# Order of VectorE's steps inside a tick: the statistics of the projection moved behind the second norm

## The chip, the cores and the metric

The kernel runs on all 8 cores of one Trainium2 chip, the same program on each. The metric is the device time of the slowest core in microseconds (us), the median of several runs. A core has TensorE (PE, with its weight loads as PEld), VectorE (DVE), ScalarE (ACT), GpSimd (POOL) and SyncE (SP), which issues the DMAs here. The engines run their own instruction streams, and only semaphores tie them together.

## The reference

The input is 128 images of 128 channels by 56 by 56. The layer adds two branches:

```
x = x + conv(ln_c(x))                    # norm over channels, then a shifted convolution
t = tokens(x)                            # per image 3136 tokens of 128 channels
t = t + scan(batchnorm(ln_t(t) @ W.T))   # y[t] = sigmoid(z[t] + y[t-1] @ V.T)
```

The batch norm's mean and variance run over all 128 x 3136 tokens, so they are known only when the last token has gone through the convolution, the second norm `ln_t` and the projection by `W`. The scan can only start then.

## The kernel before, in words

Each core owns 16 images. Since the batch norm needs all images, every core computes the first part (pass A) for all 128, as 64 pairs of images; its own 8 pairs come first, and only they are kept. Pass A takes nearly all of the time: the statistics of the last tile are taken about 2,450 us into the run. The scan over the core's own images (line 874 on VectorE) follows; the change does not touch it.

Pass A is a software pipeline written out by hand. A pair is cut into 7 tiles of 8 rows (448 tokens); one tick handles one tile at each stage, and there are 448 tiles and 476 ticks. In tick `j` each stage works on tile `j - LAG`: normalize and low part 11 (LAG_NORM), addition of the convolution 13 (LAG_CONV), second norm 25 (LAG_U), projection 27 (LAG_Z), statistics of the projection 28 (LAG_STATS). Every engine runs its own function `tick(j)` in that order, nothing is reordered at run time, and a step whose semaphore isn't there yet holds up all that is behind it on its engine. The steps of one tick:

- TensorE: spread the first and second rstd over partitions (`spread_first` lines 900 and 901, `spread_second` line 909), convolve (line 922, 18 matmuls), project both images (`project_z`, lines 932 to 938, 6 matmuls), sum up squares and values over channels (`sum_up`, lines 956, 957 and 965; for own pairs line 970 too).
- VectorE: statistics (`batch_stats`, line 757, one instruction per image), normalize (line 726), second norm (line 748), low part (line 732), add the convolution (line 740). In every second round the statistics of 14 tiles are joined (`join_stats`, line 764).
- ScalarE: squares (lines 572, 575), squares of the sum (line 587), wrap (line 594), round the normalized tile to fp16 (line 600), round the second norm's tile (line 606).
- GpSimd: join the squares and fold the channel halves (lines 338, 341), low part of the second norm (line 510).

Seven ticks make a round, one per pair. A round also makes the two norms' 1/sqrt for the next pair, a chain of small steps spread over its first three ticks (`norm_round`, line 118). I call the ticks 0 to 6 by `(j - 1) % 7`. In tick 0 ScalarE squares the sums that TensorE completed in tick 6 (lines 559 to 562), VectorE takes the variance in three steps (`norm_step` gaps 1 to 3: lines 713, 716, 719), and ScalarE takes logarithm, exponential and square (lines 611, 613, 617). Then GpSimd (line 515, tick 0), ScalarE (line 545, tick 1), GpSimd (line 504, tick 1), ScalarE (line 551, tick 2) and GpSimd (line 494, tick 2) finish a Newton step. ScalarE's step of line 545 stands ahead of everything else that ScalarE does in tick 1.

The semaphores that matter here. The second variance step also releases the bank of sums: `sum_up` of tick 0 waits for it (line 948). `project_z` of a tick writes the bank (`zbank`, one per image) that `batch_stats` of the same tick number reads out, one tile older, so TensorE waits for VectorE:

```
def project_z(t, i):
    pe.wait_ge(s_ul, t.n + 1)
    at_least(pe, s_bn, 2 * (t.n - 1) + i + 1)
```

`batch_stats` in turn waits for the projection of the tick before (line 756), `spread_first` for the low part and `convolve` for the addition of the tick before (lines 898 and 925), the low part for ScalarE's fp16 tile (line 731), and VectorE's first variance step for ScalarE's square (line 711).

Of the kernel before, what the change touches and what calls it, by code (L numbers as in the profile page):

```python
# [96 lines left out]
def at_least(eng, sem, value):  # L97

    if value > 0:
        eng.wait_ge(sem, value)  # L100
# [17 lines left out]
def norm_round(j):  # L118


    n, at = (j - LAG_SUMS) // TPI, (j - LAG_SUMS) % TPI
    return (n if 0 < n <= ROUNDS else None), at


def metaformer_layer(nc, xb, conv_w, ffn_w, ffn_v, gamma, beta, out):
# [13 lines left out]
    with ExitStack() as ctx:  # L139
# [195 lines left out]
        def join_and_fold(eng, t):  # L335

            eng.wait_ge(s_sq, t.n + 1)
            eng.tensor_tensor(sq_low[:, t.n % 2], sq_low[:, t.n % 2], sq_up, ALU.add).then_inc(s_q, 1)  # L338
            low, up = folded[:, t.pair % PLSLOTS], upper[:, t.pair % PUSLOTS].rearrange("p (r w) -> p r w", w=W)
            r = ROWS * t.g  # L340
            eng.tensor_tensor(low[:, r + 1:r + ROWS + 1, :], low[:, r + 1:r + ROWS + 1, :], up[:, r:r + ROWS, :],  # L341
                              ALU.add).then_inc(s_fold, 1)
# [314 lines left out]
        def _(dve):  # L657
# [14 lines left out]
            def projection_parts():  # L672
                for k, (dst, bank) in enumerate([(w_t, banks[2]), (v_t, banks[3]), (None, None), (wc_nat, banks[5])]):
                    dve.wait_ge(s_prep, k + 1)
                    if dst is not None:
                        dve.tensor_copy(dst[:, :], bank[:, 0:128]).then_inc(s_prepc, 1)

                dve.tensor_copy(wc_h[:, :], banks[4][:, 0:128]).then_inc(s_prepc, 1)
                dve.wait_ge(s_prepc, 4)
                dve.tensor_tensor(wc_l[:, :], banks[4][:, 0:128], wc_h[:, :], ALU.subtract).then_inc(s_prepc, 1)  # L680

            def band_parts():

                raw = banks[6][:, 0:TAPS * 128].rearrange("p (l k) -> p l k", l=TAPS)
                dve.wait_ge(s_prep, 5)
                dve.tensor_copy(cw_own[0][:, :, :], raw).then_inc(s_prepc, 1)
                dve.tensor_reduce(cw_mean[:, :], raw, mybir.AxisListType.X, ALU.add).then_inc(s_prepc, 1)
                dve.wait_ge(s_prepc, 7)  # L690
                dve.tensor_tensor(cw_own[1][:, :, :], raw, cw_own[0][:, :, :], ALU.subtract).then_inc(s_prepc, 1)
                dve.tensor_scalar(cw_mean[:, :], cw_mean[:, :], 1.0 / C, None, ALU.mult).then_inc(s_prepc, 1)
                dve.wait_ge(s_prepc, 9)
                for tap in range(TAPS):
                    dve.tensor_scalar(cw[:, tap, :], raw[:, tap, :], cw_mean[:, tap:tap + 1], None,
                                      ALU.subtract).then_inc(s_prepc, 1)
                dve.wait_ge(s_prepc, 12)
                dve.tensor_copy(cw_all[0][:, :, :], cw[:, :, :]).then_inc(s_prepc, 1)
                dve.wait_ge(s_prepc, 13)
                dve.tensor_tensor(cw_all[1][:, :, :], cw[:, :, :], cw_all[0][:, :, :], ALU.subtract).then_inc(s_prepc, 1)  # L700

            def norm_step(j, gap):

                n, tick_in = norm_round(j)
                if n is None:
                    return
                at = (tick_in, gap)
                if at == (0, 1):


                    dve.wait_ge(s_msq, n)
                    at_least(dve, s_norm, (n - 2) * NSTEPS + 2)
                    dve.tensor_tensor(var[0:64, :], sums[64:128, 0:TN], msq[0:64, n % 3], ALU.subtract).then_inc(s_sub, 1)
                elif at == (0, 2):
                    dve.wait_ge(s_sub, 2 * n - 1)
                    dve.tensor_tensor(var[32:64, :], sums[0:32, 0:TN], var[32:64, :], ALU.add).then_inc(s_sub, 1)
                elif at == (0, 3):
                    dve.wait_ge(s_sub, 2 * n)
                    dve.tensor_scalar(var[0:64, :], var[0:64, :], 0.0, epsc[:, 0:1], ALU.max, ALU.add).then_inc(s_var, 1)

            def normalize(t):

                dve.wait_ge(s_rb, t.n + 1)
                dve.wait_ge(s_fold, (t.pair + 1) * TPI)
                dve.wait_ge(s_wrapped_row, t.pair + 1)
                dve.tensor_tensor(normed(t), folded[:, t.pair % PLSLOTS, ROWS * t.g:ROWS * (t.g + 1), :],  # L726
                                  normed(t), ALU.mult).then_inc(s_xn, 1)

            def low_part(t):

                dve.wait_ge(s_xh, t.n + 1)
                dve.tensor_tensor(xhl[:, t.n % XHSLOTS, 1, :, 2:PADW], normed(t),  # L732
                                  xhl[:, t.n % XHSLOTS, 0, :, 2:PADW], ALU.subtract).then_inc(s_xl, 1)

            def add_conv(t):
                dve.wait_ge(s_conv, t.n + 1)
                if t.g in (0, XPART):
                    dve.wait_ge(s_x[t.g // XPART][t.pair % XSLOTS], 16 * (t.pair // XSLOTS + 1))
                v = xs[:, t.pair % XSLOTS, :, TN * t.g:TN * (t.g + 1)]
                dve.tensor_tensor(v, v, cbank[:, :, 0:TN], ALU.add).then_inc(s_x1, 1)  # L740

            def second_norm(t):
                dve.wait_ge(s_ru, t.n + 1)
                if t.own and t.g == 0:

                    dve.wait_ge(s_x1st, 16 * (t.pair + 1))
                v = xs[:, t.pair % XSLOTS, :, TN * t.g:TN * (t.g + 1)]
                dve.tensor_tensor(v, v, ubank[:, :, 0:TN], ALU.mult).then_inc(s_u, 1)  # L748

            def batch_stats(t):  # L750
                at = t.n % (AGG * TPI)

                if at == 0:
                    at_least(dve, s_agg, t.n // (AGG * TPI))
                for i in range(2):
                    dve.wait_ge(s_z, 2 * t.n + i + 1)
                    dve.bn_stats(zstat[:, 2 * at + i, :], zbank[i][:, 0:TN]).then_inc(s_bn, 1)  # L757

            def join_stats(t):

                if t.n % (AGG * TPI) == AGG * TPI - 1:
                    turn = t.n // (AGG * TPI)
                    dve.wait_ge(s_bn, 2 * t.n + 2)
                    dve.bn_aggr(zturn[:, turn, 1:3], zstat[:, :, :].rearrange("p n k -> p (n k)")).then_inc(s_agg, 1)

            def tick(j):
                if j < FILL:
                    join_and_fold(dve, Step(j, 0))
                if j == PREP_TICK:
                    projection_parts()  # L770
                if j == LAG_NORM - 1:
                    band_parts()
                norm_step(j, 0)
                tz, tu, tn, tc = Step(j, LAG_STATS), Step(j, LAG_U), Step(j, LAG_NORM), Step(j, LAG_CONV)
                if tz.live:
                    batch_stats(tz)
                if tn.live:
                    normalize(tn)
                norm_step(j, 1)
                if tz.live:  # L780
                    join_stats(tz)
                if tu.live:
                    second_norm(tu)
                norm_step(j, 2)
                if tn.live:
                    low_part(tn)
                norm_step(j, 3)
                if tc.live:
                    add_conv(tc)
# [25 lines left out]
            for j in range(TICKS):  # L815
                tick(j)
                if j == FIRST_SCALED:
                    scale(0)
# [308 lines left out]
```

## Time and profile before

| | us |
|---|---|
| median of 3 runs | 2825.67 (2824.45 to 2825.72) |
| the profiled execution's own time | 2839.9 |
| its span on the slowest core (core 4, mean granted clock 0.969) | 2837.8 |
| its span on core 0 (mean granted clock 0.977) | 2822.8 |
| busy on core 0: PE, DVE, ACT, POOL | 2575.0, 2341.1, 1977.7, 2199.0 |

A row of the timeline gives start, duration, engine, line, operation, tiles and, in brackets, the idle time of the engine just before it with what ended it; equal neighbours are merged (x2). The waits view lists who waited for whom, in total microseconds, times and the longest. "Granted clock" is TensorE's, as a share of 2.4 GHz. Core 0 is read below, since its clock was not held down for a long stretch as core 4's was.

### The profile page before, as it was taken

To read this page: it belongs to the slowest core of one execution; us is meant where nothing else is said; L and a number is where in the kernel's file an instruction comes from. 1 tells how busy PE (TensorE), PEld (TensorE's weight loads), DVE (VectorE), ACT (ScalarE), POOL (GpSimd) and SP (SyncE) were. 2 spreads that over 40 slices of the span, in tenths; PEclk is the share of its full clock that TensorE was granted. 3 is DMA by queue.
4 is the path that set the end of the run, shared out by engine and by line. 5 is a ranking of instruction groups with operands and counts; after the bars stand their busy time and mean duration, and the time that the engine had idled before them with its cause. 6 is when DMAs were issued, how large, how long until landed. Compare 5 with 4: busy or idle time off the path is not lost.

```text
span 2837.8 us, 51386 instructions; the slowest of 8 cores (2821.1 to 2837.8 us)
## 1 busy us (share of the span) xinstructions
PE 2597.8 (92%) x18284; PEld 1043.1 (37%) x18284; DVE 2341.1 (82%) x3492; ACT 1977.2 (70%) x3856; POOL 2198.4 (77%) x1657
## 2 busy tenths in 40 slices
PE   4999999999999999999999999999999999799996
PEld 1333333333333333333333333333333333366664
DVE  4577767888888888888888888888888889888885
ACT  3666566777777777777777777777777776466664
POOL 5577767888888888888888888888888886544444
PEclk8999988999999999999999999999999999899998
DMA  8988866666666666667766766667666652415522
GB/s 203 261 225 224 243 172 178 182 182 181 167 180 180 173 177 181 178 171 180 177 177 181 182 178 177 173 180 182 182 182 182 182 158 74 139 45 183 183 92 92
DMA packets 65095, 492.33 MB, mean 173 GB/s; under 512 B 7836, under 2 KB 9024, under 8 KB 42816
## 3 DMA queue, kind: packets, MB, share of 16 engines
q1 hardware_dynamic: 64840, 488.98, 63.5%
q8 instruction: 153, 2.51, 0.4%
q14 instruction: 102, 0.84, 0.1%
HBM read 437.27 MB, written 51.69 MB: 172 GB/s over the span
## 4 chain that ended last, share of the span: by engine, by line
PE 59%; POOL 16%; ACT 10%; issue 9%; DVE 3%; DMA 1%; SPq 1%; POOLq 0%; ACTq 0%; DVEq 0%
PE banks L922 17%; PE banks L937 13%; PE banks L956 9%; PE banks L1060 6%; POOL arena L510 4%; POOL arena L338 3%; PE banks L909 3%; PE banks L1044 3%; POOL arena L341 3%; PE banks L970 3%; POOL arena L515 2%; ACT arena L587 2%; POOL arena L504 2%; PE banks L1015 2%; POOL rstd L494 1%
## 5 line engine op out<-in xcount | busy, mean ns | idle before, releaser
L510 POOL TENSOR_TENSOR arena<-arena 128x896 f16<-128x896 f32 x448 | 856.6, 1912 | 21.0 <-ACT arena L606 20.7
L922 PE MATMUL banks<-arena,cw_all 64*128 64x448 f16 x7056 | 765.1, 360 | 43.3 <-DVE arena L740 43.3
L338 POOL TENSOR_TENSOR arena<-arena 128x448 f32<-128x448 f32 x440 | 501.3, 1139 | 354.4 <-ACT arena L575 348.1
L937 PE MATMUL banks<-arena,wc_h 128*128 128x448 f16 x1792 | 500.9, 362 | 37.8 <-POOL arena L510 36.5
L757 DVE BATCH_NORM_STATS2 arena<-banks 128x6 f32<-128x448 f32 x896 | 517.5, 618 | 5.1 <-PE banks L937 4.8
L732 DVE TENSOR_TENSOR arena<-banks,arena 128x448 f16<-128x448 f32 x448 | 278.9, 623 | 293.6 <-ACT arena L600 290.7
L341 POOL TENSOR_TENSOR arena<-arena 128x448 f32<-128x448 f32 x440 | 500.9, 1139 | 0.0
L922 PEld LDWEIGHTS banks<-arena,cw_all 64*128 64x128 f16 x7056 | 335.0, 95 | 449.7 <-issue 203.0
L740 DVE TENSOR_TENSOR arena<-arena,banks 128x896 f32<-128x896 f32 x448 | 482.6, 1077 | 7.2 <-PE banks L922 5.8
L748 DVE TENSOR_TENSOR arena<-arena,banks 128x896 f32<-128x896 f32 x448 | 482.1, 1076 | 2.6 <-PE banks L909 0.4
L572 ACT ACTIVATE arena<-arena 128x448 f32<-128x448 f32 x448 | 255.8, 571 | 326.9 <-PE banks L957 306.4
L606 ACT CAST arena<-arena 128x896 f16<-128x896 f32 x448 | 420.3, 938 | 64.3 <-DVE arena L748 63.1
L956 PE MATMUL banks<-arena,sel_pair 128*32 128x448 f32 x896 | 431.3, 564 | 22.6 <-DVE arena L341 18.9
L587 ACT ACTIVATE arena<-arena 128x896 f32<-128x896 f32 x448 | 419.7, 937 | 27.9 <-PE banks L970 14.9
L957 PE MATMUL banks<-arena,sel_pair 128*32 128x448 f32 x896 | 431.6, 564 | 0.0
L965 PE MATMUL banks<-arena,sel_one 128*32 128x448 f32 x1792 | 428.1, 556 | 0.0
L726 DVE TENSOR_TENSOR banks<-arena,banks 128x448 f32<-128x448 f32 x448 | 275.4, 615 | 75.3 <-PE banks L901 73.6
L937 PE MATMUL banks<-arena,wc_l 128*128 128x448 f16 x896 | 320.9, 358 | 0.0
L528 POOL TENSOR_TENSOR arena<-arena 128x448 f32<-128x448 f32 x112 | 151.6, 1372 | 200.1 <-ACT arena L645 200.1
L645 ACT ACTIVATE arena<-banks,vec 128x112 f32<-128x112 f32 x632 | 223.9, 354 | 114.1 <-PE banks L1060 104.0
L1060 PE MATMUL banks<-arena,v_t 128*128 128x112 f32 x1280 | 280.1, 301 | 0.4
L937 PEld LDWEIGHTS banks<-arena,wc_h 128*128 128x128 f16 x1792 | 140.6, 99 | 302.8 <-issue 139.9
(128 smaller groups left out, 3313.7 us busy)
## 6 DMA issues: line engine op xcount, KB each, us to landing
arena<-x SPq DMA_DIRECT2D x248, 784.0 KB, 9.6
arena<-x SPq DMA_DIRECT2D x64, 1792.0 KB, 8.6
arena<-x SPq DMA_DIRECT2D x64, 1344.0 KB, 8.8
x_dram<-arena SPq DMA_DIRECT2D x8, 3136.0 KB, 16.5
arena<-x_dram SPq DMA_DIRECT2D x4, 6272.0 KB, 23.1
out_x<-arena SPq DMA_DIRECT2D x4, 6272.0 KB, 20.2
arena<-x SPq DMA_DIRECT2D x8, 448.0 KB, 13.7
arena<-x SPq DMA_DIRECT2D x8, 224.0 KB, 9.3
```

The source lines that it names most:

```text
L338: eng.tensor_tensor(sq_low[:, t.n % 2], sq_low[:, t.n % 2], sq_up, ALU.add).then_inc(s_q, 1)
L341: eng.tensor_tensor(low[:, r + 1:r + ROWS + 1, :], low[:, r + 1:r + ROWS + 1, :], up[:, r:r + ROWS, :], ALU.add).then_inc(s_fold, 1)
L510: pool.tensor_tensor(ul[:, t.n % 3], xs[:, t.pair % XSLOTS, :, TN * t.g:TN * (t.g + 1)], uh[:, t.n % 3], ALU.subtract).then_inc(s_ul, 1)
L587: act.activation(x1sq[:, t.n % 2], xs[:, t.pair % XSLOTS, :, TN * t.g:TN * (t.g + 1)], ACT.Square).then_inc(s_sq1, 1)
L740: dve.tensor_tensor(v, v, cbank[:, :, 0:TN], ALU.add).then_inc(s_x1, 1)
L748: dve.tensor_tensor(v, v, ubank[:, :, 0:TN], ALU.mult).then_inc(s_u, 1)
L757: dve.bn_stats(zstat[:, 2 * at + i, :], zbank[i][:, 0:TN]).then_inc(s_bn, 1)
L922: return pe.matmul(dst, w[half, tap, :], xhl[half, t.n % XHSLOTS, a, :, tap:tap + width], start=first, stop=last)
L937: last = pe.matmul(zbank[i][:, 0:TN], w[:, :], v, start=(k == 0), stop=(k == 2))
L956: pe.matmul(bank[64:96, 0:TN], pair_row, sq_low[:, t.n % 2], start=first, stop=last)
L957: pe.matmul(bank[32:64, 0:TN], pair_row, folded[:, t.pair % PLSLOTS, ROWS * g + 1:ROWS * (g + 1) + 1, :].rearrange("p r w -> p (r w)"), st ...
L1060: pe.matmul(pre[h][n % 2][:, COLS * t:COLS * (t + 1)], v_t[:, :], y, start=False, stop=True, skip_group_check=True).then_inc(s_pre[h], 1)
```

## The change

On VectorE alone, and in pass A alone, the order inside a tick changes. Before: statistics, normalize, first variance step, join of the statistics, second norm, second variance step, low part, third variance step, addition. After: normalize, first variance step, second norm, second variance step, statistics, join of the statistics, low part, third variance step, addition. No instruction is added or removed, and no wait's value changes.

```diff
                 norm_step(j, 0)
                 tz, tu, tn, tc = Step(j, LAG_STATS), Step(j, LAG_U), Step(j, LAG_NORM), Step(j, LAG_CONV)
-                if tz.live:
-                    batch_stats(tz)
                 if tn.live:
                     normalize(tn)
                 norm_step(j, 1)
-                if tz.live:
-                    join_stats(tz)
                 if tu.live:
                     second_norm(tu)
                 norm_step(j, 2)
+                if tz.live:
+                    batch_stats(tz)
+                    join_stats(tz)
                 if tn.live:
                     low_part(tn)
                 norm_step(j, 3)
```

## Rows read from the trace of the kernel before

**Rows 1.** Waits on core 0: engine, line, what it waited for: us, times, longest.

```profile
DVE arena L732 <- ACT arena L600: 292.9, 283, 5.7
PE banks L922 <- DVE arena L740: 46.9, 115, 0.7
```

**Rows 2.** Timeline of core 0, VectorE, tick 3 of a steady round.

```profile
1502.87 1.16 DVE L757 BATCH_NORM_STATS2 arena<-banks 128x6 f32<-128x448 f32 x2
1503.94 0.61 DVE L726 TENSOR_TENSOR banks<-arena,banks 128x448 f32<-128x448 f32 x1
1504.46 1.08 DVE L748 TENSOR_TENSOR arena<-arena,banks 128x896 f32<-128x896 f32 x1
```

**Rows 3.** Timeline of core 0, TensorE: tick 3, tick 4, and tick 0's projection.

```profile
1505.56 0.55 PE L937 MATMUL banks<-arena,wc_h 128*128 128x448 f16 x2 [0.56 <-POOL arena L510]
...
1507.69 0.20 PE L900 MATMUL banks<-rstd,pick_pair 128*128 128x56 f16 x1
...
1510.20 0.55 PE L937 MATMUL banks<-arena,wc_h 128*128 128x448 f16 x2
...
1524.11 0.55 PE L937 MATMUL banks<-arena,wc_h 128*128 128x448 f16 x2
```

**Rows 4.** Timeline of core 0, GpSimd (ticks 2, 0, 1) and ScalarE (tick 0).

```profile
1503.62 1.88 POOL L510 TENSOR_TENSOR arena<-arena 128x896 f16<-128x896 f32 x1
...
1528.31 1.13 POOL L515 TENSOR_TENSOR arena<-arena 64x448 f32<-64x448 f32 x1 [0.16 <-ACT arena L617]
1531.15 1.14 POOL L338 TENSOR_TENSOR arena<-arena 128x448 f32<-128x448 f32 x1 [1.71 <-ACT arena L575]
...
1522.37 0.54 ACT L562 ACTIVATE arena<-banks 32x448 f32<-32x448 f32 x1
...
1526.44 0.58 ACT L611 ACTIVATE arena<-arena 64x448 f32<-64x448 f32 x1 [0.21 <-DVE arena L719]
```

**Rows 5.** Timeline of core 0, VectorE, tick 0: the three variance steps and the low part.

```profile
1523.00 0.63 DVE L713 TENSOR_TENSOR arena<-banks,arena 64x448 f32<-64x448 f32 x1
...
1524.77 0.61 DVE L716 TENSOR_TENSOR arena<-banks,arena 32x448 f32<-32x448 f32 x1
1525.42 0.62 DVE L732 TENSOR_TENSOR arena<-banks,arena 128x448 f16<-128x448 f32 x1
1525.96 0.44 DVE L719 TENSOR_SCALAR arena<-arena,epsc 64x448 f32<-64x448 f32 x1
```

**Rows 6.** Source view of line 757, core 0 (ns min/median/max); below, who waited for it.

```profile
L757 DVE BATCH_NORM_STATS2 arena<-banks x896: 602/616/633, 130.5 to 2452.7; 128x6 f32<-128x448 f32 x180
...
  PE banks L937: 1.2, 1
```

**Rows 7.** Timeline of core 0, own pairs: an ordinary tick, then a tick 0.

```profile
206.59 0.20 PE L900 MATMUL banks<-rstd,pick_pair 128*128 128x56 f16 x1
...
206.99 0.63 DVE L726 TENSOR_TENSOR banks<-arena,banks 128x448 f32<-128x448 f32 x1 [1.75 <-PE banks L901]
...
184.58 0.55 PE L937 MATMUL banks<-arena,wc_h 128*128 128x448 f16 x2
...
185.13 0.61 DVE L716 TENSOR_TENSOR arena<-banks,arena 32x448 f32<-32x448 f32 x1
```

**Rows 8.** Source view of line 764, core 0: ns min/median/max, first to last start us.

```profile
L764 DVE BATCH_NORM_AGGREGATE arena<-arena x32: 905/906/916, 213.7 to 2453.3; 128x2 f32<-128x168 f32 x32
```

**Rows 9.** Core 0: first spreads, tick 3 (three) and 2; a stretch's busy times, PEclk, DMA.

```profile
1284.52 0.20 PE L900 MATMUL banks<-rstd,pick_pair 128*128 128x56 f16 x1
...
1357.38 0.20 PE L900 MATMUL banks<-rstd,pick_pair 128*128 128x56 f16 x1
...
1393.48 0.20 PE L900 MATMUL banks<-rstd,pick_pair 128*128 128x56 f16 x1
...
1315.27 0.20 PE L900 MATMUL banks<-rstd,pick_pair 128*128 128x56 f16 x1 [1.58 <-DVE arena L732]
...
1316.70:1320.00 3.30, 3.30 (x20) 1.29 (x15) 2.58 (x5) 3.30 (x7) 3.14 (x3) 0.50 0.30 57
```

## The prediction

> **What bounds the kernel now.** I read the engines' busy shares first: TensorE is busiest, but no engine is full, so the round must be followed by its waits. In the waits view [rows 1] VectorE's big wait is the low part's for ScalarE's fp16 tile: 292.9 us. That is what the change fills. TensorE's convolution waits for VectorE's addition for only 46.9 us. So I asked which of these idle stretches lies on the path that repeats, and went round one steady round in the timelines.
>
> It goes like this. In tick 2 GpSimd is behind and works without a gap; its low part (line 510) ends at 1503.62 + 1.88 = 1505.50, and TensorE's projection of tick 3 starts at 1505.56 after idling 0.56 [rows 3, 4]. From there TensorE runs dense: projection to the next tick's first spread 2.13 (1505.56 to 1507.69), spread to projection 2.51 (1507.69 to 1510.20), so 4.64 a tick through ticks 4, 5 and 6 [rows 3]. Then the sums are complete, ScalarE squares them (to 1522.37 + 0.54 = 1522.91), and VectorE takes the variance at 1523.00, 1524.77 and 1525.96 [rows 4, 5]. ScalarE's logarithm starts 0.04 after the last of them (1526.40 to 1526.44); the chain goes on to GpSimd's line 515, whose wait ends on ScalarE's line 617, and back to ScalarE, whose squares of tick 1 come late and hold GpSimd for 1.71 [rows 4]. That lateness is GpSimd's backlog, and the circle closes at tick 3's projection. So two things set a steady round: TensorE's pace in ticks 4 to 6, and the chain from the sums over the variance to GpSimd. VectorE's idle before the low part is on neither, except in tick 1, where ScalarE ends it. In the rounds of the own pairs TensorE is dense throughout, and VectorE's normalize waits 1.75 for the spread [rows 7].
>
> The statistics are on neither path today: over 896 instructions TensorE's projection waited 1.2 us for them [rows 6]. The question is what they do in the new place, where they stand ahead of the third variance step, and where TensorE's projection waits for them with less time in hand.
>
> **Part one, tick 0.** Before: variance steps at 1523.00, 1524.77, low part 1525.42, third step 1525.96 [rows 5]. Normalize now comes earlier, but the first step still waits for ScalarE's square of 1522.91, so it starts at 1522.95 with the hop of 0.04: 0.05 gained, the second step at 1524.72. A step that waits for nothing follows the short one of 0.61 after 0.52 [rows 2]: statistics at 1525.24. They hold the next step for 1.07 (1502.87 to 1503.94) [rows 2]: low part at 1526.31, third step 0.54 later as now, 1526.85. That is **0.89 late**, and ScalarE's logarithm, line 515, line 545, ScalarE's squares and GpSimd's backlog follow it one for one, since each waits for the one before. Bounds: 0.7, if the first step gains more than 0.05, and 1.16, the statistics' whole busy time.
>
> TensorE loses more in that tick: its projection waits for the first of the two statistics instructions, 1525.24 + 0.62 [rows 6] + 0.06 (hop as from 1505.50 to 1505.56) = 1525.92 instead of 1524.11 [rows 3], 1.81 later. Queued behind it are the sums and the next tick's spreads, and so ScalarE's squares, which wait for the sums. In a steady round that is covered: tick 2's spread waits for the low part of tick 1, which waits for ScalarE's chain, and there TensorE idles 1.58 now [rows 9], and about 0.41 in tick 1's convolution (46.9 over 115) [rows 1]: 1.99. With that cover gone it would cost the whole 1.81. In an own round there is no cover: 185.13 + 0.52 + 0.62 + 0.06 = 186.33 against 184.58 [rows 7], **1.75 lost**.
>
> **Part two, the dense ticks.** Normalize starts 0.40 after the spread when it waits for nothing else (206.59 to 206.99) [rows 7]. From the spread: 0.40, normalize to second norm 0.52, second norm to the next step 0.99 (its 1.08 less the overlap of 0.09 that steps here have, as 1503.94 + 0.61 is 0.09 past 1504.46) [rows 2], first statistics 0.62, hop 0.06: 2.59, where TensorE gets there after 2.51 now. So **0.08 a tick**, for 3 ticks of a steady round (0.24) and for the other ticks of own rounds. Bounds: 0, if the hop is hidden by the weight load, and 0.17, if a wait loses the overlap of 0.09 once. The second image's statistics end 1.16 - 0.62 = 0.54 later, and TensorE comes to that image three matmuls later, of which two show 0.55 [rows 3], so it adds nothing.
>
> **Part three, the join.** Line 764 takes 0.91 [rows 8] and falls into tick 5 of every second round. VectorE's tick, back to back, is 1.07 + 0.52 + 0.99 + 0.54 [rows 2, 5] + 0.99 for the addition, as large as the second norm, = 4.11. With the join 5.02, against TensorE's 4.64 + 0.08 = 4.72: 0.30 too long, and it now stands ahead of the addition and is paid. It also waits for the statistics just in front of it: a step that waits for nothing starts 0.09 before its forerunner ends [rows 2], one that waits starts 0.04 after (the hop above), so 0.13 more: 0.43. By the Trainium skill (VectorE: DVE Perf Modes, section The DRAIN you can't avoid) a semaphore between two VectorE steps costs nothing extra. By that rule, 0.13 a join goes and the sum is 3.5 us lower; the rows here rather show an overlap that a wait loses.
>
> Edits at nothing: normalize and second norm come up to 1.07 earlier, but their readers (ScalarE's lines 600 and 606) feed a GpSimd that is behind. The statistics issue no DMA; SyncE's waits are for normalize, the addition, the fold and line 510, and move with the round.
>
> **The sum.** Statistics run in 63 rounds: 6 with own pairs, 55 full steady ones, 2 at the tail. Steady: 55 x (0.89 + 0.24) = 62.2. Own: 6 x 1.75 = 10.5, and 37 other ticks x 0.08 = 3.0. Joins in steady rounds: 27 x 0.43 = 11.6. Tail: 2 x 1.13 = 2.3. Together 89.6 us. Core 0's span of 2822.8 with the 2.1 that lie around (2839.9 less 2837.8) is 2824.9, 0.8 under the median; core 4's is 15 us longer at a lower clock, which is not the change's. On the median: 2825.7 + 89.6, **2915 us**. With the bounds (55 x 0.7 + 10 + 8 = 56; 55 x (1.16 + 3 x 0.17) + 11 + 6 + 15 = 124) its own range is 2882 to 2950.
>
> **Rivals.**
>
> *Faster.* If VectorE were what the next tick waits for, filling its idle before the low part would bring the addition forward, and the convolution's 46.9 us of waiting [rows 1] would go: 2779. It decides where the wait of line 925 is ended by VectorE's own queue. For it: VectorE is 83% busy and idles in every tick but one or two. By the Trainium skill (Perfetto Trace Analysis, section Optimization Strategy) one finds the gaps of the most contended engine and makes their dependencies start sooner, which speaks for this case. Against: that wait sits in ticks 1 and 2, right behind the variance steps that the statistics now delay, and tick 1's low part is held by ScalarE. 8%.
>
> *Slower still, by the clock.* TensorE was granted 0.50, its 1.2 GHz level, in a stretch [rows 9] right behind the idle of 1.58 ahead of tick 2's spread; that round and the next, with its recovery, took 72.86 (1284.52 to 1357.38), against 36.10 for one without (1357.38 to 1393.48) [rows 9], so such a fall costs 0.66. The change puts an idle of 1.8 into each tick 0. If each of the 63 were answered so, on top: 42 us, 2957. Against: ahead of tick 2 the idle gets shorter, so falls of today may go, and in tick 0 a fall is partly covered. By the Trainium skill (TensorE: Matmul & The Clock Gate, section HAM oscillation — how this bites in real kernels) an array that waits between bursts is throttled again at each; the trace agrees in the first of the three rounds shown and not in the other two [rows 9]. 12%.
>
> *Less slow.* If the variance chain has slack that I don't see, only TensorE's part stays: 55 x 0.24 + 10.5 + 3.0 + 11.6 = 38, so 2864. 10%.
>
> *Nothing.* The statistics fill idle time that nobody waits for: 2826. The 0.05 in hand at the first variance step speaks against. 4%.
>
> **How the numbers follow.** My own case gets 66%. With the clock and the less-slow case, slower has 88%, no change 4%, faster 8%; 0.2% (5.6 us) is about what a measurement here can tell from no change. The range runs from 2855, which takes in the less-slow case, to 2960, the clock's; it leaves out the faster case, the unchanged one and thin tails.
>
> **What would show it.** Tick 3's spread to the next round's: 36.10 now, 37.2 after. A new wait of TensorE's line 937 for VectorE's line 757: 63 x 1.8 and about 200 x 0.08, some 130 us instead of 1.2. From the second variance step to the third: 1.19 now (1524.77 to 1525.96), 2.13 after. Own rounds longer by 2.2. The low part's wait for ScalarE [rows 1] about halved, with no gain from it. I am wrong if that wait of line 937 stays small, if GpSimd's line 515 doesn't come late, or if the round is set elsewhere: then the time is near or under 2826.

## The result, and the profile after

The kernel with the change took a median of 3019.24 us (2994.73 to 3090.85, four runs) against 2825.69 (2824.45 to 2825.8). The ratio is **1.0602, 95% interval 1.0581 to 1.0623**, so about 2995.7 us (2825.69 x 1.0602): slower, as forecast, but 81 us above the forecast and 36 above its range. Some runs here, of the kernel before too, had cores held at a lower clock for a while; ratios and spans below are of undisturbed runs and cores.

In the profiled execution after, core 0's span is 2984.7 us against 2822.8: 161.9 us are to be found. The waits of core 0 (engine, line, what it waited for: us, times, longest) come first, as in [rows 1]; line numbers of TensorE are one lower after (899 for 900, 921 for 922, 936 for 937).

```profile
DVE banks L726 <- PE banks L900: 249.3, 272, 2.8
PE banks L936 <- DVE arena L757: 186.1, 188, 3.4
...
DVE arena L732 <- ACT arena L600: 183.1, 128, 5.7
...
ACT arena L611 <- DVE arena L719: 131.3, 66, 2.1
```

VectorE's normalize, now the first step of its tick, waits 249.3 for the spread. The new wait is there too: TensorE's projection waits for the statistics for 186.1 us where it waited for 1.2 [rows 6], and the forecast had said some 130. VectorE's wait ahead of the low part fell from 292.9 [rows 1] to 183.1, by less than the half that was forecast, and nothing was gained by it. ScalarE's logarithm (line 611) waits 2.0 us a round for the third variance step (131.3 over 66). A steady round from tick 3's first spread to the next, in TensorE's timeline of core 0:

```profile
1477.41 0.20 PE L899 MATMUL banks<-rstd,pick_pair 128*128 128x56 f16 x1
...
1501.90 0.54 PE L936 MATMUL banks<-arena,wc_h 128*128 128x448 f16 x2 [1.96 <-DVE arena L757]
...
1516.10 0.20 PE L899 MATMUL banks<-rstd,pick_pair 128*128 128x56 f16 x1
1521.38 0.20 PE L899 MATMUL banks<-rstd,pick_pair 128*128 128x56 f16 x1
...
1526.21 0.20 PE L899 MATMUL banks<-rstd,pick_pair 128*128 128x56 f16 x1
...
1554.59 0.20 PE L899 MATMUL banks<-rstd,pick_pair 128*128 128x56 f16 x1
```

The two rounds are 38.69 (1477.41 to 1516.10) and 38.49 (1516.10 to 1554.59); they alternate so, the longer one with the join, where the rounds before were 36.09. Of the steady rounds of before, 14 of 53 (the 55 without the first and the last) had a clock fall (a stretch in which TensorE is granted 0.50 of its clock); these were 37.42, and those right behind them 35.45. A dense tick is 4.83 (1521.38 to 1526.21) instead of 4.64. Inside tick 0, the projection starts after an idle of 1.96. VectorE's tick 0 of the same round, and below it GpSimd's (the answers to [rows 5] and [rows 4]):

```profile
1498.70 0.63 DVE L713 TENSOR_TENSOR arena<-banks,arena 64x448 f32<-64x448 f32 x1 [0.30 <-ACT arena L562]
1499.36 1.09 DVE L748 TENSOR_TENSOR arena<-arena,banks 128x896 f32<-128x896 f32 x1
1500.47 0.61 DVE L716 TENSOR_TENSOR arena<-banks,arena 32x448 f32<-32x448 f32 x1
1501.12 1.16 DVE L757 BATCH_NORM_STATS2 arena<-banks 128x6 f32<-128x448 f32 x2
1502.31 0.62 DVE L732 TENSOR_TENSOR arena<-banks,arena 128x448 f16<-128x448 f32 x1
1502.86 1.13 DVE L719 TENSOR_SCALAR arena<-arena,epsc 64x448 f32<-64x448 f32 x1
```

```profile
1500.77 1.12 POOL L341 TENSOR_TENSOR arena<-arena 128x448 f32<-128x448 f32 x1
1501.86 1.88 POOL L510 TENSOR_TENSOR arena<-arena 128x896 f16<-128x896 f32 x1
```

From the first variance step to the end of the third it is now 5.29 (1498.70 to 1502.86 + 1.13 = 1503.99) against 3.40 (1523.00 to 1526.40) [rows 5]: 1.89 longer, where the forecast had counted on 0.94 (0.89 and the 0.05 that the first step gains). Of the 0.95 in between, 0.69 is the third step's own length (1.13, not 0.44), and 0.26 are two gaps: second step to statistics 0.65, statistics to low part 1.19, where the forecast had 0.52 and 1.07. The next view says that the long third step is the rule. It is the source view of line 719 on core 0 (ns min/median/max), before and then after:

```profile
L719 DVE TENSOR_SCALAR arena<-arena,epsc x66: 434/439/858, 31.8 to 2422.2; 64x448 f32<-64x448 f32 x66
```

```profile
L719 DVE TENSOR_SCALAR arena<-arena,epsc x66: 434/1133/1146, 31.1 to 2575.8; 64x448 f32<-64x448 f32 x66
```

**The account of core 0's 161.9 us.** Beside each term is the forecast's.

| where | measured | us | forecast |
|---|---|---|---|
| steady rounds, tick 0 | 55 x 1.81 (split off by the second experiment) | 99.6 | 49.0 |
| steady rounds, dense ticks | 55 x 0.58 = 55 x 3 x 0.19 | 31.9 | 13.2 |
| joins | 27 x 0.19 (38.69 against 38.49) | 5 | 11.6 |
| rounds of own pairs | 6 x (46.0 less 42.91) | 18.5 | 13.5 |
| tail | last spread to last statistics, 67.7 less 53.1 | 14.6 | 2.3 |
| clock falls of before, no longer paid | 53 x (36.27 mean less 36.09) | -9.5 | 0 |
| sum | | 160.1 | 89.6 |

The tail's two ends on core 0 after are the last first spread, at 2548.3 (line 899's source view), and the last statistics, at 2615.4:

```profile
L757 DVE BATCH_NORM_STATS2 arena<-banks x896: 602/616/633, 134.3 to 2615.4; 128x6 f32<-128x448 f32 x180
```

The second of the two instructions ends 0.6 after that start, so 67.7 (2616.0 less 2548.3). Before it was 53.1: 2453.1 less 2400.1, by the last start of 2452.7 [rows 6], read in the same way.

### The profile page after: what moved, and what is told of

The parts are those of the page before. It is cut to its first block, busy times and chain, and to the rows that moved or that the text cites. A ratio compares the mean times of both kernels' runs of the same rounds, so it can differ in the third digit from the quotient of the medians.

```text
span 2992.6 us, 51386 instructions; the slowest of 8 cores (2984.7 to 2992.6 us)
## 1 busy us (share of the span) xinstructions
PE 2613.7 (87%) x18284; PEld 1033.0 (35%) x18284; DVE 2396.1 (80%) x3492; ACT 1963.1 (66%) x3856; POOL 2188.8 (73%) x1657
## 4 chain that ended last, share of the span: by engine, by line
PE 38%; DVE 31%; issue 10%; ACT 10%; POOL 8%; DMA 1%; SPq 1%; ACTq 0%; DVEq 0%; POOLq 0%
PE banks L936 11%; DVE arena L748 10%; DVE arena L757 7%; PE banks L955 7%; PE banks L1059 6%; DVE banks L726 4%; PE banks L921 3%; DVE arena L740 3%; PE banks L1043 3%; PE banks L969 3%; POOL arena L515 2%; POOL arena L338 2%; POOL arena L504 2%; POOL arena L341 2%; DVE arena L719 2%
## 5 line engine op out<-in xcount | busy, mean ns | idle before, releaser
L510 POOL TENSOR_TENSOR arena<-arena 128x896 f16<-128x896 f32 x448 | 847.1, 1891 | 35.4 <-ACT arena L606 35.1
L921 PE MATMUL banks<-arena,cw_all 64*128 64x448 f16 x7056 | 745.5, 353 | 32.5 <-DVE arena L740 30.2
L936 PE MATMUL banks<-arena,wc_h 128*128 128x448 f16 x1792 | 496.4, 359 | 224.0 <-DVE arena L757 186.1
L341 POOL TENSOR_TENSOR arena<-arena 128x448 f32<-128x448 f32 x440 | 499.1, 1134 | 0.0
L955 PE MATMUL banks<-arena,sel_pair 128*32 128x448 f32 x896 | 445.8, 581 | 20.7 <-DVE arena L341 18.1
L956 PE MATMUL banks<-arena,sel_pair 128*32 128x448 f32 x896 | 446.0, 581 | 0.0
L964 PE MATMUL banks<-arena,sel_one 128*32 128x448 f32 x1792 | 442.7, 574 | 0.0
## 6 DMA issues: line engine op xcount, KB each, us to landing
x_dram<-arena SPq DMA_DIRECT2D x8, 3136.0 KB, 14.6
```

The lines of the kernel that those rows point to most:

```text
L510: pool.tensor_tensor(ul[:, t.n % 3], xs[:, t.pair % XSLOTS, :, TN * t.g:TN * (t.g + 1)], uh[:, t.n % 3], ALU.subtract).then_inc(s_ul, 1)
L921: return pe.matmul(dst, w[half, tap, :], xhl[half, t.n % XHSLOTS, a, :, tap:tap + width], start=first, stop=last)
L936: last = pe.matmul(zbank[i][:, 0:TN], w[:, :], v, start=(k == 0), stop=(k == 2))
L955: pe.matmul(bank[64:96, 0:TN], pair_row, sq_low[:, t.n % 2], start=first, stop=last)
L956: pe.matmul(bank[32:64, 0:TN], pair_row, folded[:, t.pair % PLSLOTS, ROWS * g + 1:ROWS * (g + 1) + 1, :].rearrange("p r w -> p (r w)"), st ...
L964: ins = pe.matmul(bank[rows, 0:TN], sel_one[:, 31 - r:63 - r], x1sq[:, t1.n % 2, i], start=first, stop=last)
```

## The experiments

**1 and 2: tick 0 against the other ticks.** The kernel after, with the old order in tick 0 alone; and the kernel before, with the new order in tick 0 alone.

```diff
+first = norm_round(j)[1] == 0
+if first and tz.live:
+    batch_stats(tz)
 if tn.live:
     normalize(tn)
 norm_step(j, 1)
+if first and tz.live:
+    join_stats(tz)
...
 norm_step(j, 2)
-if tz.live:
+if not first and tz.live:
     batch_stats(tz)
     join_stats(tz)
```

> The changed kernel, but in tick 0 of each round the old order (statistics first). Theory A (the loss sits in tick 0, where the third variance step comes 1.83 us late, 0.7 of it because it runs into GpSimd's line 510): the chain of the variance is as in the kernel before, and what stays is TensorE's wait in the dense ticks (3 x 0.19 a steady round, 37 x 0.19 in own rounds), the joins and the tail: 31 + 7 + 5 + 13, about 2880 us, steady rounds 36.7 us. Rival B (the loss is TensorE's waiting for the statistics in every tick, and tick 0 is covered in steady rounds as forecast): over 2940 us, steady rounds over 37.6 us.

The second kernel has the same edit with `!= 0` in place of `== 0`.

> The kernel before, but in tick 0 of each round the new order (statistics behind the second variance step). Theory A: 55 x 1.83 in steady rounds and 6 x 1.95 in own ones, less up to 11 for falls of the clock that no longer cost: 2925 to 2940 us, steady rounds 37.9 us. Rival B (tick 0 costs what was forecast, 0.89 a steady round): 2885 us, steady rounds 37.0 us.

The first took 1.0196 times the time before (1.0102 to 1.029), the second 1.0447 (1.0357 to 1.0538). First the spreads of tick 3 in the first kernel's timeline (core 0), then in the second's:

```profile
1303.32 0.20 PE L904 MATMUL banks<-rstd,pick_pair 128*128 128x56 f16 x1
...
1339.99 0.20 PE L904 MATMUL banks<-rstd,pick_pair 128*128 128x56 f16 x1
...
1376.84 0.20 PE L904 MATMUL banks<-rstd,pick_pair 128*128 128x56 f16 x1
```

```profile
541.81 0.20 PE L904 MATMUL banks<-rstd,pick_pair 128*128 128x56 f16 x1
...
579.72 0.20 PE L904 MATMUL banks<-rstd,pick_pair 128*128 128x56 f16 x1
...
617.62 0.20 PE L904 MATMUL banks<-rstd,pick_pair 128*128 128x56 f16 x1
```

The first kernel's rounds are 36.67 and 36.85: 0.58 over 36.09, the dense ticks' part, and the join's 0.18 in every second one. The second's are 37.91 and 37.90: 1.81 over 36.09, tick 0's part. The two parts add up to the rounds after (36.09 + 0.58 + 1.81 = 38.48). So tick 0 holds three quarters of the loss, and line 719 has a median of 1134 ns in the second kernel too.

**3: the third variance step against GpSimd.** After, with GpSimd's low part of tick 0 held back until the third step is done.

```diff
 at_least(pool, s_z, 2 * (t.n - 2))
+if n is not None and at == 0:
+    pool.wait_ge(s_var, n)
 pool.tensor_tensor(ul[:, t.n % 3], xs[...
```

> The changed kernel, but in tick 0 GpSimd's line 510 waits until the third variance step is done. If that step takes 1.12 us instead of 0.44 because line 510 runs when it comes (theory A): it takes 0.44 or less again, the chain behind it is 0.7 us earlier, steady rounds about 37.9 us, the time 35 to 40 us below the changed kernel's. If the step is long for a reason of VectorE's own (rival C, what ran on VectorE just before it): it stays at 1.1 and the time does not fall, or rises as GpSimd's line 510 is now late.

It took 1.0465 times the time before (1.0386 to 1.0545), with spans of 2954.8 to 2960.0 against 2984.7 to 2992.6 after. The rounds are 37.90 and 38.09, so 0.59 less than after. Core 2: the source view of the third step (line 721 here), then the timelines of VectorE and GpSimd in a tick 0.

```profile
L721 DVE TENSOR_SCALAR arena<-arena,epsc x66: 434/435/855, 31.5 to 2545.3; 64x448 f32<-64x448 f32 x66
```

```profile
1524.53 0.43 DVE L721 TENSOR_SCALAR arena<-arena,epsc 64x448 f32<-64x448 f32 x1
...
1525.14 1.88 POOL L512 TENSOR_TENSOR arena<-arena 128x896 f16<-128x896 f32 x1 [1.56 <-DVE arena L721]
```

GpSimd now idles 1.56 for VectorE, and the kernel is faster for it, by some 31 us in these spans where 35 to 40 were expected. The third step is back to 0.43, which shows that GpSimd's instruction had lengthened it.

**4: the third step ahead of the statistics.** After, with that one step moved.

```diff
 norm_step(j, 2)
+norm_step(j, 3)
 if tz.live:
     batch_stats(tz)
     join_stats(tz)
 if tn.live:
     low_part(tn)
-norm_step(j, 3)
```

> The changed kernel, with the third variance step straight behind the second, ahead of the statistics. Theory A (the chain of the variance sets the steady round): the third step starts about 0.65 us behind the second, ahead of GpSimd's line 510, takes 0.44 or less, the chain is not late; steady rounds 36.5 to 37.0 us, the time near 2900 us; own rounds stay at 46 us. Rival D (TensorE's projection in tick 0, which comes 2 us late for the statistics, sets the round): no gain, over 2970 us.

It gained nothing: 1.06 (1.0476 to 1.0723), with undisturbed spans of 2979.7 to 2992. Core 2: VectorE's tick 0, with GpSimd's line 341 below; then three spreads of tick 3 with the projection of a tick 0 between them; then a stretch's windows (start and end, length, busy times of PE, PEld, DVE, ACT, POOL, granted clock, DMA share, GB/s).

```profile
500.52 0.61 DVE L716 TENSOR_TENSOR arena<-banks,arena 32x448 f32<-32x448 f32 x1
501.17 1.02 DVE L719 TENSOR_SCALAR arena<-arena,epsc 64x448 f32<-64x448 f32 x1
502.11 1.14 DVE L757 BATCH_NORM_STATS2 arena<-banks 128x6 f32<-128x448 f32 x2
...
500.81 1.12 POOL L341 TENSOR_TENSOR arena<-arena 128x448 f32<-128x448 f32 x1
```

```profile
477.90 0.20 PE L899 MATMUL banks<-rstd,pick_pair 128*128 128x56 f16 x1
...
514.64 0.20 PE L899 MATMUL banks<-rstd,pick_pair 128*128 128x56 f16 x1
...
539.52 0.90 PE L936 MATMUL banks<-arena,wc_h 128*128 128x448 f16 x2 [2.89 <-DVE arena L757]
...
552.82 0.20 PE L899 MATMUL banks<-rstd,pick_pair 128*128 128x56 f16 x1
```

```profile
539.40:542.70 3.30, 3.18 (x14) 0.93 (x14) 2.02 (x3) 1.86 (x4) 2.31 (x2) 0.50 0.64 261
```

The third step did not take the 0.44 that was expected: it comes ahead of line 510, but runs into line 341, takes 1.02 and ends at 502.19, 0.26 after line 341 (501.93). That is early enough: from the first step to the third's end it is 3.44 here, against 3.41 before (medians of the steady rounds). The first of the rounds shown is 36.74 (477.90 to 514.64), what the theory of the chain gave, and only 0.07 over the 36.67 of experiment 1, though TensorE's projection idles 2.89 in its tick 0: TensorE's loss there is covered, as forecast. The second is 38.18 (514.64 to 552.82). In it the projection comes after an idle of 2.89, and the granted clock is 0.50, the 1.2 GHz level, right behind: 0.90 for a pair of matmuls that takes 0.54. On cores 0 to 3 such falls hit 49 to 53 of the 53 steady rounds. On core 2 those hit last 37.9 to 39.4, and the four others 36.74. The step's moving does take the chain back, and the clock takes that gain away: the whole time is what rival D said, but not for its reason. This is the loss that the prediction had as a rival, 0.66 a fall; here it is 1.6 on the mean. The Trainium skill (TensorE: Matmul & The Clock Gate, section HAM oscillation — how this bites in real kernels) says that an array that waits long enough between bursts is throttled again at each wait; the trace agrees in most rounds of this kernel and not in all (the first of the two above has the wait of 2.89 too and no fall).

**5: the hop from the statistics to the projection.** After, with the two waits of the projection the other way round.

```diff
 def project_z(t, i):
-    pe.wait_ge(s_ul, t.n + 1)
     at_least(pe, s_bn, 2 * (t.n - 1) + i + 1)
+    pe.wait_ge(s_ul, t.n + 1)
```

> The changed kernel, with the two waits in front of TensorE's projection written in the other order (for the statistics first, for line 510 second). If the 0.16 us between the end of the statistics and the projection belong to the wait that is written second (theory E; in the kernel before, the projection started 0.06 after line 510, whose wait is written first): 0.06 behind the statistics, dense ticks 4.73 us instead of 4.83, but 0.16 behind line 510 in tick 3; steady rounds 0.2 shorter (about 38.4 us in the mean), own rounds 0.6 shorter, 15 us in all. If VectorE's statistics always take that long to be seen (rival F): nothing moves, steady rounds 38.6 us.

The timelines of VectorE and TensorE, core 2, one tick 0:

```profile
1495.24 1.16 DVE L757 BATCH_NORM_STATS2 arena<-banks 128x6 f32<-128x448 f32 x2
...
1495.93 0.55 PE L936 MATMUL banks<-arena,wc_h 128*128 128x448 f16 x2 [1.87 <-DVE arena L757]
```

The first statistics instruction ends at 1495.86 (1495.24 + 0.62) and the projection starts 0.07 later; after, it was 0.16 (1501.12 + 0.62 = 1501.74 to 1501.90). The other price came as expected too: behind line 510, whose wait is now the second, the projection of tick 3 starts after 0.15 instead of 0.06. Rounds without a fall are 38.32 and 38.58, 0.14 less than after on the mean, and the rounds of own pairs are 0.53 shorter (45.47 for 46.0). But falls cost again where they come in tick 2: a round with one and the next take 39.85 and 37.81, or 39.58 and 38.07, so the mean of all is back at 38.52 to 38.60. The ratio, 1.0556 (1.0461 to 1.065), does not tell it from the kernel after. So the hop is shown, and its worth in whole time isn't.

**6: the tail.** After, with the old order where there is nothing left to normalize.

```diff
+first = not tn.live
+if first and tz.live:
+    batch_stats(tz)
...
+if first and tz.live:
+    join_stats(tz)
...
-if tz.live:
+if not first and tz.live:
     batch_stats(tz)
     join_stats(tz)
```

> The changed kernel, but the old order in the ticks at the end of pass A that have no normalize any more (17 ticks, from the last first spread on). If the new order costs there as well (67.5 us from the last first spread to the last statistics on core 0, 53.0 in the kernel before): 53 to 55 us again and 13 us less in all. If the longer tail comes from TensorE's clock alone: 65 us or more.

It took 1.0458 (1.0414 to 1.0503). On undisturbed cores the tail is 53.7 to 54.2 instead of 67.7 to 72.4, the spans are 2970.5 to 2973.7, and the steady rounds are unchanged at 38.57. On core 2 the last statistics start at 2606.2, and the last first spread was at 2552.7 (line 904's source view):

```profile
L757 DVE BATCH_NORM_STATS2 arena<-banks x896: 602/616/633, 135.8 to 2606.2; 128x6 f32<-128x448 f32 x180
```

**7: is the variance chain already as early as it can be?** Before, with the third step straight behind the second.

```diff
 norm_step(j, 2)
+norm_step(j, 3)
 if tn.live:
     low_part(tn)
-norm_step(j, 3)
```

> The kernel before, with the third variance step straight behind the second, ahead of the low part. Theory A says that this step ends 0.24 us behind the GpSimd instruction that runs when it comes: it comes 0.54 earlier, waits for the end of line 341, takes about 1.0 us instead of 0.44 and ends where it did; no gain, steady rounds 36.1 us, within 0.2% of the kernel before. Rival C (no such tie to GpSimd): it takes 0.44, ScalarE's logarithm starts 0.2 earlier (then held by line 606), steady rounds 35.9 us, 11 us less.

The ratio is 0.9965 (0.9926 to 1.0004). The third step starts half a microsecond earlier and ends where it did (line 719, core 0):

```profile
L719 DVE TENSOR_SCALAR arena<-arena,epsc x66: 445/980/1049, 31.6 to 2409.7; 64x448 f32<-64x448 f32 x66
```

Rounds are 36.05 to 36.09: nothing gained there, as expected. But all 53 are so, where 14 of before have a clock fall, and the undisturbed spans are 2807.9 to 2810.9, some 12 us under 2821 to 2825. The expectation of no change in the whole time missed that. The traces show one difference where the falls of before stand: TensorE's idle ahead of tick 2's first spread is 1.05 in each steady round (below), and was 1.58 [rows 9]. That the shorter idle is the reason is not shown.

```profile
1093.33 0.20 PE L900 MATMUL banks<-rstd,pick_pair 128*128 128x56 f16 x1 [1.05 <-DVE arena L732]
```

**8: the chain first on every engine.** Before, from round 10 on, with the variance steps ahead of the second norm on VectorE, the logarithm's group ahead of the fp16 copy on ScalarE, and line 515 ahead of line 510 on GpSimd. `early(j)` is true in tick 0 from round 10 on; the other rounds keep the old places (those lines of the edit are left out, but for VectorE's second step).

```diff
+    if early(j):
+        norm_step(j, 2)
+        norm_step(j, 3)
     if tu.live:
         second_norm(tu)
-    norm_step(j, 2)
+    if not early(j):
+        norm_step(j, 2)
...
+    if early(j):
+        first_estimate()
     t = Step(j, LAG_U)
...
+    if early(j):
+        pool.wait_ge(s_norm, (n - 1) * NSTEPS + 1)
+        pool.tensor_tensor(newton, newton, var[0:64, :], ALU.mult).then_inc(s_norm, 1)
     t = Step(j, LAG_ULOW)
```

> The kernel before, with the chain of the variance put first in tick 0 of the steady rounds, on all its engines: VectorE's three variance steps ahead of the second norm, ScalarE's lines 611 to 617 ahead of line 606, GpSimd's line 515 ahead of line 510. Theory A (this chain sets the steady round): the third step ends about 1.1 us earlier, GpSimd's line 338 of tick 1 starts 0.9 to 1.1 us earlier, steady rounds about 35.1 us, 50 us less than the kernel before (2775). Rival D (TensorE sets the round once its projection of tick 1 waits longer for line 510): steady rounds 36 us or more, no gain.

The first time it ran at 2792.66 (2782.85 to 2951.76), with undisturbed spans of 2753.5 to 2759.0 and these spreads of tick 3 (core 0):

```profile
1254.79 0.20 PE L918 MATMUL banks<-rstd,pick_pair 128*128 128x56 f16 x1
...
1289.89 0.20 PE L918 MATMUL banks<-rstd,pick_pair 128*128 128x56 f16 x1
```

That is 35.10 a round. That set gave no interval, so the same kernel ran again:

> The kernel of e8 once more, for an interval. Steady rounds 35.1 us, spans of the cores at full clock 2754 to 2760 us, 2 to 2.5% under the kernel before.

Ratio **0.9771** (0.9754 to 0.9789), with the same rounds and undisturbed spans of 2753.0 to 2757.9; its runs went from 2759.9 to 3048.55. Of the 65 us, some 52 are the shorter round (53 x 0.99); most of the rest are the falls of before, of which no steady round has one here. Both kernels are beaten by putting the repeating chain first: the change had put work ahead of it.

**9: the two gaps.** After, with the second variance step ahead of the second norm.

```diff
 norm_step(j, 1)
+norm_step(j, 2)
 if tu.live:
     second_norm(tu)
-norm_step(j, 2)
```

> The changed kernel, with the second variance step straight behind the first, so that the second norm stands between it and the statistics. Theory H (an instruction waits for the whole of VectorE's earlier work when the partitions that it starts at differ from those of the last one, and the second variance step starts at partition 32, so both the statistics and the low part behind it were held): only the second norm is held; second norm to statistics 0.99, statistics to low part 1.07 instead of 1.19, first to third step 3.9 us apart instead of 4.16. As the third step still runs into line 510, it ends where it did, steady rounds 38.6 us. Rival: 1.19 stays, as the spacing comes from the statistics' own waits.

One execution was measured, of 2992.3 us. VectorE's tick 0 on core 0:

```profile
1500.10 0.63 DVE L713 TENSOR_TENSOR arena<-banks,arena 64x448 f32<-64x448 f32 x1 [0.30 <-ACT arena L562]
1500.76 0.61 DVE L716 TENSOR_TENSOR arena<-banks,arena 32x448 f32<-32x448 f32 x1
1501.41 1.09 DVE L748 TENSOR_TENSOR arena<-arena,banks 128x896 f32<-128x896 f32 x1
1502.41 1.16 DVE L757 BATCH_NORM_STATS2 arena<-banks 128x6 f32<-128x448 f32 x2
1503.49 0.61 DVE L732 TENSOR_TENSOR arena<-banks,arena 128x448 f16<-128x448 f32 x1
1504.01 1.39 DVE L719 TENSOR_SCALAR arena<-arena,epsc 64x448 f32<-64x448 f32 x1
```

Statistics to low part is 1.08 again, and first to third step 3.91 instead of 4.16: the 0.25 are gone. They don't reach the round (38.49 and 38.68): the third step starts earlier and just takes longer, 1.39, since it ends with GpSimd's line 510 either way.

**10: all four sizes taken out at once.** Experiments 9, 3, 5 and 6 in one kernel, by the edits shown there.

> The changed kernel with what made it dearer than forecast taken out, each by the edit tried above: GpSimd's line 510 of tick 0 behind the third variance step, the second step ahead of the second norm, TensorE's wait for the statistics written first, the old order at the tail. If these four are all that the forecast missed: steady rounds 37.4 to 37.6 us where the clock does not fall (0.6 + 0.3 + 0.2 under 38.6), own rounds 45.5, 54 us from the last first spread to the last statistics, spans of the cores at full clock near 2920 us, which is the forecast's sum. If something else of the same size is missing: over 2945 us.

It took 2920.85 (2919.33 to 2922.74), ratio 1.0337 (1.0322 to 1.0353), with spans of 2912.9 to 2917.2. The spreads of tick 3 on core 0:

```profile
1334.98 0.20 PE L906 MATMUL banks<-rstd,pick_pair 128*128 128x56 f16 x1
...
1372.48 0.20 PE L906 MATMUL banks<-rstd,pick_pair 128*128 128x56 f16 x1
...
1410.27 0.20 PE L906 MATMUL banks<-rstd,pick_pair 128*128 128x56 f16 x1
```

Rounds of 37.50 and 37.79, own rounds of 45.34. The forecast's own round is 37.43 on the mean (36.09 + 0.89 + 0.24 + half of 0.43); here it is 37.64, where it was 38.58. A dense tick is 4.75 from first spread to first spread, and tick 3's hop behind line 510 is 0.08 longer by the swapped waits, so tick 0's part is 37.50 - 36.09 - 3 x 0.11 - 0.08 = 1.00, near the 0.89 of the forecast. The 0.2 a round that are left come to some 11 us, and about as much is not paid because this kernel has few clock falls (mean granted clock 0.988, against 0.977 before). So most of the miss goes with these four; that 2921 falls within 6 us of the forecast is in part those two balancing out.

## Why the prediction was wrong

The step that failed is the price of tick 0's variance chain: the forecast carried the third step's 0.44 over to its new time and counted no wait of VectorE for GpSimd. There the step meets GpSimd's line 510 and takes 1.13, and tick 0 costs a steady round 1.81 for the 0.89 of the forecast. The direction, the place and the chain that sets the round were right; this size was the largest that wasn't, and smaller ones follow below. The steady round was forecast at 37.2 and is 38.5.

**The path: right.** The variance chain has no slack, and its lateness goes through one for one: 1.89 more from the first step to the third's end, less the 0.05 gained, against 1.81 more in the round (experiment 2). It does so in the other kernels too: the chain (medians of the steady rounds; 3.41 before) is 4.59 in experiment 3, 3.44 in experiment 4 and 2.31 in experiment 8, and the round, less the 0.58 of the dense ticks where they have it, 37.32, 36.16 and 35.10. That is 1.18, 0.03 and -1.10 for the chain beside 1.23, 0.07 and -0.99 for the round. The rivals that called the step covered (nothing, less slow) are out. So is the faster one: filling VectorE's idle time brought nothing. The page that it leaned on (the Trainium skill, Perfetto Trace Analysis, section Optimization Strategy) has one look for the gaps of the engine that one is optimizing for; the most contended engine was TensorE (2575.0 busy against VectorE's 2341.1), so the rule did not speak for VectorE's gaps.

**"Low part at 1526.31, third step 0.54 later as now, 1526.85": wrong, the largest term.** The forecast moved the step and kept its duration. In the kernel before it starts 0.20 before GpSimd's line 341 ends (1525.01 + 1.15 = 1526.16) and ends at 1526.40, 0.24 after, ahead of line 510. GpSimd's timeline of before, core 0:

```profile
1525.01 1.15 POOL L341 TENSOR_TENSOR arena<-arena 128x448 f32<-128x448 f32 x1
1526.11 2.04 POOL L510 TENSOR_TENSOR arena<-arena 128x896 f16<-128x896 f32 x1
```

Moved 0.9 later, it comes when line 510 is already running (1501.86 to 1503.74) and ends 0.25 after that (1503.99). The Trainium skill (SBUF — State Buffer, section SBUF: two separate sides) has a rule for it: VectorE and GpSimd share a pair of ports. A VectorE instruction that needs the pair (one in a two-port mode, or one with two inputs in SBUF, where `arena` lies) and a GpSimd instruction lock it against each other: the one that starts first keeps it for its whole length, and the other is blocked. The trace agrees, with 0.43 for the step where GpSimd is held off, and 0.98 to 1.39 where it runs into GpSimd; the low part, which reads `banks` too, keeps its 0.62 beside line 510 (1502.31). Both places lie beside GpSimd's work; what decides is whether the step or line 510 starts first, and that is what the change turned round. From the rows of before it could be worked out: line 510 would run from 1526.16 for 1.88 to 1528.04, and the step would end 0.24 after, at 1528.28, which is 0.99 later than the 1527.29 (1526.85 + 0.44) that the forecast implies. The round came out 0.92 longer in tick 0 than forecast (1.81 less 0.89).

**"A step that waits for nothing follows the short one of 0.61 after 0.52 [rows 2]": wrong by 0.13, and 0.12 once more.** The pair in [rows 2] isn't the pair in question. [rows 5] shows the second variance step itself, followed after 0.65 (1524.77 to 1525.42). It writes from partition 32 on, and its neighbours from 0. By the Trainium skill (VectorE: DVE Perf Modes, section Two Vector instructions with no wait between them) an instruction whose operands start in another group of 32 partitions than those last read or written in the same memory starts only when all before are finished. The trace agrees: 0.65 and 1.19 behind that step, 0.52 to 0.55 and 1.07 or 1.08 where none is near (experiments 4 and 9). The change put the statistics between that step and the low part. They read only `banks`, so for the low part that step is still the last that read `arena`, and one hold became two. In the round they are hidden by the late third step.

**"0.62 [rows 6] + 0.06 (hop as from 1505.50 to 1505.56)": wrong by 0.10.** It is 0.16 from the statistics and was 0.06 from GpSimd because of where the wait stands: the projection waits first for GpSimd's counter and then for the statistics'. Swapped, the hop is 0.07 from the statistics and 0.15 from GpSimd (experiment 5). The trace of before had a pair of the same kind: the convolution, 0.15 after the addition (1526.33 + 1.07 = 1527.40 to 1527.55). This is the dense ticks' 0.19 for 0.08, and it went three times into every steady round.

**"Tail: 2 x 1.13": wrong by 12 us.** The forecast priced the rounds and not the ticks: the last 17 ticks have no normalize to go first, so all 17 are a plain chain in which the statistics stand later, each some 0.86 longer on the mean (14.6 over 17). Experiment 6 gives it back.

**"0.43 a join": too dear.** It cost 0.19, so that the term is 5 and not 12. The lost overlap that the forecast added is in the trace of after (core 0):

```profile
872.11 1.16 DVE L757 BATCH_NORM_STATS2 arena<-banks 128x6 f32<-128x448 f32 x2
873.30 0.91 DVE L764 BATCH_NORM_AGGREGATE arena<-arena 128x2 f32<-128x168 f32 x1
```

The join starts 0.03 after the statistics' end (873.27), where a step that waits for nothing starts 0.09 before: 0.12 for the 0.13 of the forecast. So the 0.30 for a tick too long was what was too dear; by the difference, 0.07 of it came. By the Trainium skill's rule of a semaphore that costs nothing extra (VectorE: DVE Perf Modes, section The DRAIN you can't avoid), the 0.12 would not be there; here the trace decides against it.

**The clock: a rival, and right in another kernel.** In the kernel after, falls hit 23 of core 0's 53 steady rounds, all behind tick 0's idle of 1.96, and lengthen none, since the variance chain and not TensorE sets the round: TensorE's idle ahead of tick 2's first spread is 1.36 in the rounds without a fall and 0.2 to 0.5 in those with one. In experiment 9, 0 to 4 rounds of a core have a fall, and their mean is the same (38.57 to 38.59). Before, 14 falls stood behind tick 2's idle and cost 9.5 us, which the new order saves; the prediction had named both as speaking against this rival. In experiment 4, where the chain is shorter, falls took the whole gain.

## What to carry to other kernels

An engine's idle time is worth filling only if it lies on the path that repeats; else the filling delays what stands behind it, and each step behind it must be priced at its new time. There, ask anew which other engine is running, what the instruction's neighbours are, and in which order its reader waits: a duration read at the old place need not hold at the new one. Where a chain through several engines sets the round, put its steps first on every engine (2.3% here).

## What the runs showed of the hardware that I had not expected

- A `TENSOR_SCALAR` of 64x448 f32 takes 0.43 on VectorE alone, and 1.13 (0.98 to 1.39 over the experiments) when it runs into a GpSimd instruction; it ends 0.24 to 0.26 after GpSimd's instruction does. The blocked time shows as its own busy time, and not as a wait.
- When the same step came first, GpSimd's line 510 paid instead: 2.04 for 1.88, started at 1526.11 while the step was running to 1526.40.
- Which of two waits is written first is worth 0.09 to TensorE (0.16 and 0.07). In the records the second one is an instruction of its own ahead of the weight load.
- The granted clock fell to 0.50, the 1.2 GHz level, right behind some of TensorE's idles and not behind others as long: behind 1.58 in 14 of 53 rounds (before), 1.96 in 23 (after), 2.89 in 49 (experiment 4, core 2). What a fall costs depends on where it stands: 0.7 for a round and the next before, nothing after, and in experiment 4 the 1.7 us a round that the chain had gained.
